# Moving the copies of the scaled results in unit 14, and the order of the stores in the last chunk of stage A

### What is the reference?

```python
x = x + 0.5 * ffn(layernorm(x))        # base matmul + bias + own and shared low-rank adapters
x = x + attention(layernorm(x))        # q, k, v; softmax(q k / 4, causal); values; output projection
x = x + 0.5 * ffn(layernorm(x))
```

### What was edited?

In unit 14 ScalarE copies the four upper parts behind jobs 24, 28, 32 and 36 and no longer behind 19, 23, 27 and 31. In the last chunk of stage A the sync engine's queue of stores goes values 0 and 1, rows 0 and 1, values 2 and 3, rows 2 and 3, and no longer all four tiles of rows and then all four of values. The other chunks keep their order.

```diff
-                for t in range(CT):
+
+                def rows_out(t):
                     sp.wait_ge(*x1b_made[i * CT + t])
                     sp.dma_start(x1_view[:, bass.ds(i * CT + t, 1), :],
                                  x1_b[:, t % 2:t % 2 + 1, :]).then_inc(x1_out[t % 2].sem, 16)
-                for t in range(CT):
+
+                def values_out(t):
                     sp.wait_ge(*v_taken[i * CT + t])
                     dst = v_scr[bass.ds(row, 1), bass.ds(half * CH + t * P, P), :].rearrange("a p v -> p (a v)")
                     src = v_tile[:, t % 2, :, :].rearrange("p h v -> p (h v)")
                     sp.dma_start(dst, src).then_inc(v_out[t % 2].sem, 16)
+
+                if last:
+                    for a in (0, 2):
+                        for out in (values_out, rows_out):
+                            out(a)
+                            out(a + 1)
+                else:
+                    for out in (rows_out, values_out):
+                        for t in range(CT):
+                            out(t)
...
-RESULT_AT = {19: 0, 23: 1, 27: 2, 31: 3}
+RESULT_AT = {24: 0, 28: 1, 32: 2, 36: 3}
```

### What does the profiler show before the change?

One profiled execution on the slowest core, in us unless ns is written; L12 is line 12 of the kernel. 1 busy time (PEld: TensorE's weight loads), 2 busy tenths in 40 slices (PEclk: granted clock), 3 DMA queues, 4 the chain that ended last, 5 costly groups with the idle time before them and its releaser, 6 DMA issues. The chain is left out here.

```text
span 793.8 us, 16838 instructions
## 1 busy us (share of the span) xinstructions
PE 749.9 (94%) x5324; PEld 476.0 (60%) x5324; DVE 579.3 (73%) x818; ACT 419.0 (53%) x849; POOL 245.1 (31%) x481
## 2 busy tenths in 40 slices
PE   6799999999898999999999999999999899989997
PEld 4688888888665444544454444544554455658885
DVE  5757656576477898889888888889888855346763
ACT  3533132142013777787877787778778754522121
POOL 4325332342201223322232223322334422235541
PEclk9999999999997999999999999999999879999999
DMA  9855253341984786458754785468658404317811
GB/s 299 239 172 213 80 193 129 135 185 45 225 199 111 122 105 92 75 68 104 95 79 70 93 102 79 73 82 111 82 153 110 63 10 67 134 51 164 205 53 53
DMA packets 68575, 93.64 MB, mean 118 GB/s; under 512 B 29821, under 2 KB 30333, under 8 KB 68205
## 3 DMA queue, kind: packets, MB, share of 16 engines
q1 hardware_dynamic: 68236, 92.22, 55.1%
q10 hardware_dynamic: 288, 0.79, 0.5%
HBM read 57.48 MB, written 35.39 MB: 117 GB/s over the span
## 5 line engine op out<-in xcount | busy, mean ns | idle before, releaser
L1460 ACT ACTIVATE b_probs<-ps 128x512 f32<-128x512 f32 (+2 forms) x640 | 312.9, 559 | 104.6 <-PE ps L1623 101.8
L1145 DVE TENSOR_REDUCE top<-ps 128x2 f32<-128x1024 f32 (+2 forms) x256 | 231.9, 953 | 32.8 <-PE ps L1199 31.8
L1442 POOL TENSOR_SCALAR_AFFINE_SELECT b_probs<-b_probs 128x256 f32<-128x256 f32 x256 | 103.9, 415 | 273.4 <-ACT b_probs L1460 270.4
L1623 PE MATMUL ps<-early_q_pack,early_k_pack 50*128 50x512 f32 (+3 forms) x528 | 154.0, 406 | 2.6 <-ACT b_probs L1460 2.4
L1199 PE MATMUL ps<-early_k_pack,early_q_pack 48*128 48x512 f32 (+3 forms) x440 | 113.3, 378 | 14.2 <-DVE top L1145 11.1
L1639 PE MATMUL ps<-b_probs,v_pack 128*17 128x512 f32 (+3 forms) x1056 | 111.7, 495 | 1.5 <-POOL b_probs L1442 0.9
L1199 PEld LDWEIGHTS ps<-early_k_pack,early_q_pack 48*128 48x128 f32 x440 | 65.4, 193 | 75.3 <-DVE top L1145 54.2
L1623 PEld LDWEIGHTS ps<-early_q_pack,early_k_pack 50*128 50x128 f32 x528 | 72.3, 187 | 51.7 <-ACT b_probs L1460 43.6
L1133 DVE TENSOR_REDUCE top<-ps 128x8 f32<-128x1024 f32 x64 | 75.8, 1221 | 22.9 <-PE ps L1214 21.7
L1623 PE MATMUL ps<-b_q_pack,b_k_pack 50*128 50x512 f32 (+3 forms) x240 | 72.6, 410 | 1.3 <-ACT b_probs L1460 1.3
L645 ACT ACTIVATE parts<-ps,a_b_qk 128x512 fp32r<-128x512 f32 x32 | 22.1, 689 | 87.8 <-PE ps L94 44.8
(11 more groups left out here) (184 smaller groups left out, 1190.0 us busy)
## 6 DMA issues: line engine op xcount, KB each, us to landing
early_q_pack<-q_scr SPq DMA_DIRECT2D x66, 128.0 KB, 5.3
q_scr<-parts SPq DMA_DIRECT2D x16, 512.0 KB, 2.8
k_scr<-parts SPq DMA_DIRECT2D x16, 512.0 KB, 2.8
early_k_pack<-k_scr SPq DMA_DIRECT2D x60, 128.0 KB, 5.7
v_scr<-a_v_tile SPq DMA_DIRECT2D x16, 272.0 KB, 2.1
a_x_in<-x SPq DMA_DIRECT2D x16, 256.0 KB, 2.8
x_scr<-a_x_b SPq DMA_DIRECT2D x16, 256.0 KB, 2.1
o_scr<-o_t SPq DMA_DIRECT2D x128, 32.0 KB
```

The source lines that it names most:

```text
L1145: last = dve.tensor_reduce(kinds(kind, 1, 1)[:, e, :, 0, q], banks[:, :, at:at + w], AX.X, ALU.max)
L1442: pool.affine_select(out=diagonal, in_=diagonal, compare_op=ALU.is_ge, fill=0.0, base=0, pattern=[[0, PAIRS], [1, P]], channel_multiplier= ...
L1460: act.activation(probs[:, s % PBUF, e, pairs[0]:pairs[-1] + 1, 0:w], ps[:, exp_bank(r, j), 0:len(pairs) * w].rearrange("p (r n) -> p r n", ...
L1623: mm = pe.matmul(ps[:, exp_bank(r, j), n * w:(n + 1) * w], k_pack[r][rows_of(e, SROWS), pairs[n], kt * P:(kt + 1) * P], q_pack[r][rows_of( ...
```

### How long did it take before?

| What | Value |
|---|---|
| time, median of 3 runs | 799.9 us (790.48 to 800.24) |
| the profiled execution's own time | 795.48 us |
| its span in the profile | 793.8 us |
| TensorE (PE) busy | 749.9 us, 94% |
| VectorE (DVE) busy | 579.3 us, 73% |
| ScalarE (ACT) busy | 419.0 us, 53% |
| GpSimd (POOL) busy | 245.1 us, 31% |
| mean granted TensorE clock | 0.981 |

### Faster or slower?

Faster: a run takes 0.73% less time than it did.

The changed kernel takes 789.17 us (median of 20 runs, 784.08 to 795.20) against 796.38 us before (20 runs in the same comparison). The ratio is 0.9927 with a 95% interval of 0.9904 to 0.9951: 4 to 8 us faster, well inside 2%.

What follows compares the result with a forecast made beforehand. TensorE, busy for 94% of the span, was taken as the bound, with both changes filling short holes in its work. Terms -1.3 - 4.0 + 0.6 - 2.0 = -6.7 us gave 793.2 from 799.9 us; likeliest 792.5, range 785 to 800 us.

Steps and rivals of the forecast that it cites:

- The wait in unit 14: Unit 14: ScalarE reaches its first scaled tile 1.27 us early; copies five jobs later remove TensorE's 1.34 us idle time.
- The low clock behind it: Unit 14, behind the hole: two 6 us stretches at 0.58 and 0.57 return to full clock, at most 5.1 us, counted 4.0.
- the terms for unit 14: Unit 14: 1.3 us for the wait and 4.0 us for the clock gained, 0.6 us lost to the late fourth copy.
- The fourth copy at the hand-over: End of unit 14: the fourth copy, behind job 36, may hold up the hand-over to unit 15 by 0.63 us.
- The forecast's way to a slower time: Hand-over to unit 15: low clock returns behind a hole from the late fourth copy, lasting through its projection; about 803 us.
- The stores: Stage A's last chunk: values first brings sums about 7 us earlier, removing TensorE's 2.43 us wait; counted 2.0 us.
- The sum: Whole kernel: -1.3 - 4.0 + 0.6 - 2.0 = -6.7 us, so 793.2 us from the median of 799.9 us.

### Why was the prediction right in direction and total, and wrong in its shares?

The forecast was 792.5 us with 785 to 800 us as the range, a little faster and within 2%. The kernel took 789.17 us against 796.38 us, ratio 0.9927 (0.9904 to 0.9951). The forecast gain of 6.7 us was counted from 799.9 us, the median of three runs, which lay 3.5 us above that of twenty; so the time itself came out lower than forecast though the gain was met.

The main cause of the outcome is the part of the change in stage A: with values stored first, VectorE no longer waits 9.3 us for a buffer of v's tiles, and the first maxima behind it no longer hold up TensorE by 2.4 us. With the stores changed alone the kernel took 792.10 us (ratio 0.9959, 0.9924 to 0.9995), and with two more buffers for v in the old order, which takes the same wait away by another road, 790.93 us (0.9929, 0.9892 to 0.9967). By mean times the stores bring 4.2 +- 1.5 us and the copies 2.1 +- 1.5 us of the 6.3 us.

- **The wait in unit 14.** The prediction said that ScalarE reaches the first scaled tile 1.27 us too early, that TensorE stands idle 1.34 us for it, and that copies five exponentials later find it ready. That was right: after the change the wait is gone, though GpSimd began later still. With the first of the four copies alone put back to its old place the kernel took 793.16 us (ratio 0.9957), no better than with the stores changed alone, so this one place carries what the copies bring. When instead the tiles were scaled early enough for the copies in their old places, the wait was gone too and the unit's stretch (from the copy of `o_t` in its middle to the next one) took 21.83 us in the trace, much as the changed kernel's 21.70 us; but the kernel took 796.81 us, no less than before, and why stays open.
- **The low clock behind it: the step that failed.** The prediction took the 5.1 us that two stretches at 0.58 and 0.57 cost in the profile and booked 4.0 us of it. In the profiled execution of the change it did come back: the stretch in unit 14 fell from 28.58 to 21.70 us. But it is not in every run. Four traces have the first copy in its old place and waiting. In two of them the clock stayed at 1.00, and the stretch took 24.12 and 24.37 us; TensorE's hole was 0.62 and 0.87 us there. In the two with low clock, 28.58 and 30.78 us, it was 1.34 and 2.50 us. The hole itself differs from execution to execution, as it depends on when GpSimd can begin the scaling. Over the timed runs moving the copies raised the mean clock by 0.0016 +- 0.0022, which at 5.7 us for 0.01 is 0.9 +- 1.3 us in place of 4.0. With the copies moved alone the kernel took 793.89 us, ratio 0.9982 (0.9947 to 1.0016), where the terms for unit 14 (1.3 + 4.0 - 0.6) had promised 4.7 us; at equal clock they are worth 1.2 +- 0.7 us, about the hole itself. The term was mis-sized because a stretch seen in one execution was priced as if it were in all.
- **The fourth copy at the hand-over.** Priced at 0.6 us. In the profiled executions TensorE's idle time there grew by about 0.2 us (0.66 + 0.56 us after, 0.45 + 0.56 us before). The forecast's way to a slower time, a low clock through unit 15's projection, did not show in a trace: with the copies moved alone the clock fell to 0.72 in one stretch of 6 us there, which costs 1.7 us, and it fell so before the change too.
- **The stores.** Priced at 2.0 us from a hole of 2.43 us. Right in mechanism, and too small: 4.2 +- 1.5 us by mean times, of which 2.4 +- 0.7 us stand at equal clock and the rest goes with a mean clock of 0.9837 instead of 0.9805. The profile of the change hides it: there the first scores came after an idle time of 2.00 us and a stretch at clock 0.72, and from the last copy of x_t to the first exponential 46.49 us went by against 46.34. All traces together show it: the four in which VectorE waits 9 us or more have 46.3 to 48.7 us there, the three with the new order 43.4, 43.6 and 46.5 us, and the one with four buffers 44.5 us.
- **The sum.** At equal clock the two parts, -2.4 and -1.2 us, add up to the whole, -3.5 +- 0.6 us. The rest of the difference goes with the clock: the mean over the runs was 0.9854 after and 0.9805 before, and at 5.7 us for 0.01 that is 2.8 us. Mean times differ by 6.3 us, which is the two together. The prediction's 6.7 us thus came near by luck: one term was too large (4.7 us for unit 14, measured 2.1) and one too small (2.0 us for the stores, measured 4.2). That the change raises the mean clock because it leaves fewer holes fits most kernels here (those that lack the hole in stage A had 0.983 to 0.985, the one with a hole of its own at unit 14's start 0.970), but no experiment held it apart.

The low level is the lower of TensorE's two, 0.50 of 2.4 GHz, 1.2 GHz: in the trace with a 2.50 us hole, a window behind it shows exactly 0.50 and an engine busy all the time. The Trainium skill, "TensorE: Matmul & The Clock Gate", Part 1, says that half rate is the default state and that activity lifts the gate. The low stretches shown here stand behind holes, which fits that; the traces also show holes of 0.6 to 2.4 us with no fall behind them. The same part of that page says that the point at which the clock changes under sustained work varies from run to run. No run here shows that point by itself, but two traces agree with it: at the same place in stage A a hole of 2.43 us had clock 1.00 behind it and, with the tiles scaled early, one of 2.46 us had 0.72.

Of the 9.33 us for which VectorE waited before the change, 5.4 us went by before the store was even issued, behind the stores of all rows. The Trainium skill, "DMA: Bandwidth & Descriptors", section "Anatomy of one DMA — SWDGE (gpsimd) path", puts about 2 us of fixed cost on a transfer, most of it the confirmation of the write; that figure is for transfers issued by GpSimd, and these are issued by SyncE. Here the store of v issued at 207.20 us released VectorE at 211.18 us, 4.0 us later, and the one issued at 199.21 us, among loads, at 204.73 us, 5.5 us later, where half of the sixteen such stores land within 2.2 us. Four such stores through two buffers, behind the rows, are what made the wait.

### What carries over to other kernels?

A queue of stores frees buffers in the order in which it issues them, so store first what the next engine is waiting to overwrite, or give it the buffers; here either did the work. Where a profile shows a low clock behind a short hole, price the hole itself and count the clock as a share of runs: in another execution the hole may be shorter, or as long and yet followed by full speed. When runs carry their mean clock, compare kernels at the same clock: differences of 1 to 3 us that the spread of 10 us hides come out, and parts add up. What a change brings by way of the clock drops out of that comparison and has to be read from the mean clocks. And a load moved earlier in a queue of transfers moves everything behind it later: with the load of the reciprocals one unit earlier the kernel took 806.40 us, 1.6% more than before.

### What did the runs show of the hardware that was not expected?

- 0.01 of mean granted clock is worth 5.7 us (5.4 to 6.1) of an execution of 790 us, less than the 7.9 us that the same share of the whole span would be. In unit 14 TensorE at half speed stayed busy all the time, while it idles a little at full speed.
- The same kernel spreads by over 10 us from run to run (784.08 to 795.20 us), and the spread follows the clock: about the fitted line the scatter is 1.1 us.
- In unit 14 a late load sets the size of TensorE's hole: GpSimd began the scaling 1.30, 1.56, 2.01 and 3.20 us after the copy of `o_t`, and the holes were 0.62, 0.87, 1.34 and 2.50 us, each about 0.7 us less.
- A hole of 2.65 us in stage A (copies moved alone), and one of 2.46 us (tiles scaled early), was followed by a stretch at clock 0.72, where one of 2.43 us at the same place in the kernel before was followed by 1.00 throughout. The two windows, before and then with the copies alone:

```profile
215.00:221.00 6.00, 5.24 (x28) 3.86 (x29) 4.41 (x7) 0.69 (x1) 0.00 (x0) 1.00 0.86 214
```

```profile
215.00:221.00 6.00, 5.29 (x22) 4.01 (x24) 3.58 (x5) 0.01 (x1) 0.00 (x0) 0.72 0.86 211
```
